# A recommender's last 128 samples in whole pairs, and projections by 64-row matmuls side by side

**Profiler page.** One profiled execution on the slowest core, in us unless ns is written; L12 is line 12 of the kernel. 1 busy time (PEld: TensorE's weight loads), 2 busy tenths in 40 slices (PEclk: granted clock), 3 DMA queues, 4 the chain that ended last, 5 costly groups with the idle time before them and its releaser, 6 DMA issues.

```text
span 156.2 us, 3910 instructions
## 1 busy us (share of the span) xinstructions
PE 117.6 (75%) x1578; PEld 90.2 (58%) x1578; DVE 58.9 (38%) x137; ACT 39.2 (25%) x117; POOL 101.7 (65%) x112
## 2 busy tenths in 40 slices
PE   0569979868988655988378649779554989999683
PEld 0433345435557545977267539777443878778671
DVE  1382354232326452144235511265441134464031
ACT  3001332223253331013233401113530121153012
POOL 5677777777777777777777777777777777500000
PEclk9999999999999996599975855999995599996999
DMA  4997645453593244323323343333345312100400
GB/s 113 277 211 136 173 68 76 52 53 39 42 204 29 32 42 81 25 27 31 30 23 32 29 82 32 27 31 26 32 37 83 26 25 33 27 7 4 63 2 5
DMA packets 11546, 9.23 MB, mean 59 GB/s; under 512 B 3263, under 2 KB 9000, under 8 KB 11528
## 3 DMA queue, kind: packets, MB, share of 16 engines
q0 software_dynamic: 3328, 3.41, 24.7%
q1 hardware_dynamic: 7399, 4.51, 13.7%
q10 hardware_dynamic: 800, 1.05, 2.2%
HBM read 7.98 MB, written 0.00 MB: 51 GB/s over the span
## 4 chain that ended last, share of the span: by engine, by line
POOL 32%; DMA 25%; PE 24%; issue 12%; DVE 2%; ACT 1%; SPq 1%; POOLq 1%
POOL emb L348 29%; DMA emb<-in_L_rec_tables_dram,index 19%; PE ps_h L627 8%; PE ps_h L667 4%; PE ps_h L680 3%; PE ps_t L594 3%; POOL emb_split L357 3%; DMA rows<-in_L_rec_top_w_dram 3%; DMA emb_split<-in_L_rec_tables_dram,index_split 2%; PE ps_g L646 2%; PE ps_p L611 2%; PE ps_p L606 2%; DMA inter<-dots 1%; SPq L286 1%; POOLq L156 1%
## 5 line engine op out<-in xcount | busy, mean ns | idle before, releaser
L348 POOL DMA_INDIRECT emb<-in_L_rec_tables_dram,index x94 | 90.0, 957 | 30.0 <-issue 24.4
L503 DVE TENSOR_TENSOR feats<-ps_p,cols 128x256 f32<-128x256 f32 (+1 forms) x57 | 27.0, 474 | 55.1 <-PE ps_p L606 51.0
L606 PE MATMUL ps_p<-embT,wp 128*128 128x128 f32 x188 | 34.0, 312 | 0.1
L594 PE MATMUL ps_t<-ident,emb 128*128 128x128 f32 x47 | 16.2, 344 | 23.6 <-DMA emb<-in_L_rec_tables_dram,index 20.5
L606 PEld LDWEIGHTS ps_p<-embT,wp 128*128 128x128 f32 x188 | 29.6, 224 | 3.1 <-issue 2.6
L390 ACT COPY embT<-ps_t 128x128 f32<-128x128 f32 (+1 forms) x57 | 15.0, 264 | 52.5 <-PE ps_t L594 52.0
L594 PEld LDWEIGHTS ps_t<-ident,emb 128*128 128x128 f32 x47 | 7.2, 154 | 31.2 <-DMA emb<-in_L_rec_tables_dram,index 24.6
L667 PE MATMUL ps_h<-inter,wt 128*128 128x128 f32 (+1 forms) x128 | 20.2, 315 | 1.2 <-DMA inter<-dots 1.2
L667 PEld LDWEIGHTS ps_h<-inter,wt 128*128 128x128 f32 (+1 forms) x128 | 18.9, 228 | 1.7 <-DMA inter<-dots 1.5
L646 PE MATMUL ps_g<-feats 128*32 128x27 f32 x1024 | 14.0, 203 | 2.1 <-issue 1.7
L516 DVE COPY dots<-ps_g 32x216 f32<-32x216 f32 x32 | 11.9, 372 | 8.7 <-PE ps_g L646 8.1
(11 more groups left out here) (41 smaller groups left out, 63.7 us busy)
## 6 DMA issues: line engine op xcount, KB each, us to landing
emb<-in_L_rec_tables_dram,index POOLq DMA_INDIRECT x94, 3.4
wp<-in_L_rec_proj_w_dram SPq DMA_DIRECT2D x2, 416.0 KB, 6.2
num<-in_r_num_dram ACTq DMA_DIRECT2D x1, 512.0 KB, 4.1
wb<-in_L_rec_bot_w_dram ACTq DMA_DIRECT2D x1, 512.0 KB, 5.4
wb<-in_L_rec_bot_w_dram SPq DMA_DIRECT2D x1, 512.0 KB, 7.8
wt0n<-in_L_rec_top_w_dram SPq DMA_DIRECT2D x1, 512.0 KB, 4.8
wt<-in_L_rec_top_w_dram SPq DMA_DIRECT2D x1, 512.0 KB, 5.3
inter<-dots SPq DMA_DIRECT2D x8, 64.0 KB, 2.7
```

Source lines behind the costliest of these rows:

```text
L348: nc.gpsimd.indirect_dma_start(emb[:, f, :], None, table_rows, bass.IndirectOffsetOnAxis(ap=index[:, t, f:f + 1].bitcast(u32), axis=0),).t ...
L503: nc.vector.tensor_tensor(by_sample(t)[:, :, qs, 2 * j + 1:2 * j + 3], ps_p[k % 2][:, :, 0:QUAD * count].rearrange("p f (g q) -> p g q f", ...
L594: nc.tensor.transpose(ps_t[0:rows_k, :], src, ident[:]).then_inc(emb_transposed, 1)
L606: last = nc.tensor.matmul(ps_p[k % 2][:, f, :], wp[:, 2 * j + f, :], embT[:, k % 2, :], start=True, stop=True)
```

**Starting point.**

| | before |
|---|---|
| time, median of 3 runs (lowest to highest) | 158.92 us (158.14 to 161.0) |
| profiled execution: its time, its span | 157.96 us, 156.2 us |
| TensorE matmuls busy, count | 117.6 us (75%), 1578 |
| VectorE busy | 58.9 us (38%) |
| ScalarE busy | 39.2 us (25%) |
| GpSimd busy | 101.7 us (65%), 104 gathers among it |
| mean granted TensorE clock | 0.902 |
| chain that ended last: GpSimd, DMA, TensorE, issue | 32%, 25%, 24%, 12% |

**Reference program.**

```python
x = num
for w, b in bot:                       # 256 -> 512 -> 256 -> 128
    x = leaky(x @ w + b)
emb = vmap(lambda t, i: t[i], in_axes=(0, 1))(tables, cat)      # 26 tables of 25000 x 64
sp = einsum('fbe,fep->fbp', emb, proj_w) + proj_b[:, None, :]   # 64 -> 128
feats = concatenate([x[None], sp], axis=0).transpose(1, 0, 2)
dots = einsum('bne,bme->bnm', feats, feats)
out = concatenate([dots[:, triu[0], triu[1]], num], axis=1)     # 351 + 256
for w, b in top[:-1]:                  # 607 -> 512 -> 256
    out = leaky(out @ w + b)
out = sigmoid(out @ w + b)             # 256 -> 1
```

**Change tried.** The last tile takes 13 whole pairs like the others, so there are 52 steps instead of 57, still with 104 gathers. Its four dot groups all come behind its last step, and the top steps of tile 2 are placed anew between its steps. The weights are no longer padded: each pair's weights lie in the two halves of the partitions, and the two matmuls of a pair read 64 partitions each and write two PSUM banks. The two banks are now one buffer, so a projection waits for the feature write of the pair before, where it waited for that of the pair before that. The zero fills, the split indices and the tiles of the split go.

```diff
-    SPLIT = 5
-    WHOLE = PAIRS - SPLIT
-    STEPS = [(t, j, None) for t in range(TILES) for j in range(PAIRS if t < TILES - 1 else WHOLE)]
-    STEPS += [(TILES - 1, j, h) for h in range(2) for j in range(WHOLE, PAIRS)]
+    STEPS = [(t, j) for t in range(TILES) for j in range(PAIRS)]
...
         return {0: (("dots", u, 1),), 1: (("dots", u, 2),), 2: (("dots", u, 3),),
-                5: (("top0", u, 0),), 7: (("top0", u, 1),), 9: (("top0", u, 2),), 11: (("top0", u, 3),),
-                13: (("top1", u, 0),), 14: (("dots", t, 0),), 15: (("dots", t, 1),)}
+                5: (("top0", u, 0),), 6: (("top0", u, 1),), 8: (("top0", u, 2),), 9: (("top0", u, 3),),
+                11: (("top1", u, 0),)}
...
-        wp = sb("wp", [P, NF, P])
-        wp_odd = sb("wp_odd", [EMB, SPLIT, P])
+        wp = sb("wp", [P, PAIRS, P])
...
-        ps_p = [pb(f"ps_p{i}", [P, 4, P])[:, 0:2, :] for i in range(2)]
+        ps_p = pb("ps_p", [P, 2, 4, P])[:, :, 0, :]
...
             def project_pair(k):
...
-                if k >= 2:
-                    pe.wait_ge(feats_placed, k - 1)
-                if half == 0 and j == WHOLE:
-                    pe.wait_ge(odd_loaded, 16)
+                if k >= 1:
+                    pe.wait_ge(feats_placed, k)
                 for f in range(2):
-                    if half is None:
-
-                        last = nc.tensor.matmul(ps_p[k % 2][:, f, :], wp[:, 2 * j + f, :], embT[:, k % 2, :],
-                                                start=True, stop=True)
-                    else:
-
-                        weights = wp[0:EMB, 2 * j, :] if f == 0 else wp_odd[:, j - WHOLE, :]
-                        last = nc.tensor.matmul(ps_p[k % 2][:, f, 0:P // 2], weights,
-                                                embT[0:EMB, k % 2, P // 2 * f:P // 2 * f + P // 2],
-                                                start=True, stop=True)
+                    part = slice(EMB * f, EMB * f + EMB)
+                    last = nc.tensor.matmul(ps_p[:, f, :], wp[part, j, :], embT[part, k % 2, :],
+                                            start=True, stop=True)
...
-                if group in (0, GROUPS // 2):
-                    pe.wait_ge(feats_placed, steps_done(t, group))
+                if group == 0:
+                    pe.wait_ge(feats_placed, PAIRS * (t + 1))
                     pe.wait_ge(x_placed, t + 1)
...
-            for group in range(OWN, GROUPS):
+            for group in range(GROUPS):
                 dot_group(TILES - 1, group)
```

More of the change, by code:

```diff
@@ L121, in last_plan @@
         return {0: (("dots", u, 1),), 1: (("dots", u, 2),), 2: (("dots", u, 3),),
-                5: (("top0", u, 0),), 7: (("top0", u, 1),), 9: (("top0", u, 2),), 11: (("top0", u, 3),),
-                13: (("top1", u, 0),), 14: (("dots", t, 0),), 15: (("dots", t, 1),)}
+                5: (("top0", u, 0),), 6: (("top0", u, 1),), 8: (("top0", u, 2),), 9: (("top0", u, 3),),
+                11: (("top1", u, 0),)}
     PLANS = [{}] + [whole_plan(t) for t in range(1, TILES - 1)] + [last_plan(TILES - 1)]
-    OWN = 2
     def projected_at(k):
@@ L171, in recommender_kernel @@
         index = sb("index", [P, TILES, NF], i32)
[L173 to L176, removed]
         ident = sb("ident", [P, P])
@@ L196, in recommender_kernel @@
         emb = sb("emb", [P, NF, EMB])
-        emb_split = sb("emb_split", [P, 2 * SPLIT, EMB])
         embT = sb("embT", [P, 2, P])
@@ L220, in recommender_kernel @@
         index_ready = sem("index_ready")
-        split_loaded = sem("split_loaded")
-        split_ready = sem("split_ready")
         num_loaded = sem("num_loaded")
@@ L228, in recommender_kernel @@
         proj_loaded = sem("proj_loaded")
-        odd_loaded = sem("odd_loaded")
         top0_loaded = sem("top0_loaded")
@@ L235, in recommender_kernel @@
         ident_ready = sem("ident_ready")
-        wp_padded_low = sem("wp_padded_low")
-        wp_padded_high = sem("wp_padded_high")
         wt0_zeroed = sem("wt0_zeroed")
@@ L242, in recommender_kernel @@
         gathered = [sem(f"gathered{j}") for j in range(PAIRS)]
-        gathered_split = [sem(f"gathered_split{u}") for u in range(2 * SPLIT)]
         num_transposed = sem("num_transposed")
@@ L289, in _ @@
             even_odd = proj_w.rearrange("(j two) e p -> two e j p", two=2)
-            wp_pairs = wp[:].rearrange("q (j two) p -> q j two p", two=2)
             for half in range(2):
-                sp.dma_start(wp_pairs[EMB * half:EMB * half + EMB, :, half, :],
-                             even_odd[half]).then_inc(proj_loaded, 16)
+                sp.dma_start(wp[EMB * half:EMB * half + EMB, :, :], even_odd[half]).then_inc(proj_loaded, 16)
             sp.dma_start(wb1[:], bot_w1.rearrange("(c p) h -> p c h", p=P)).then_inc(bot1_loaded, 16)
@@ L300, in _ @@
                          ).then_inc(top0_num_loaded, 16)
[L301 to L305, removed]
             sp.wait_ge(wt0_zeroed, 1)
@@ L310, in _ @@
             sp.dma_start(wt1[:], top_w1.rearrange("(c p) h -> p c h", p=P)).then_inc(top1_loaded, 16)
-            sp.dma_start(wp_odd[:], even_odd[1][:, WHOLE:PAIRS, :]).then_inc(odd_loaded, 16)
             for t in range(TILES):
@@ L334, in _ @@
                                     pattern=[[-1, P]], channel_multiplier=1).then_inc(ident_ready, 1)
-            wp_pairs = wp[:].rearrange("q (j two) p -> q j two p", two=2)
             pool.wait_ge(ident_ready, 1)
-            nc.gpsimd.memset(wp_pairs[EMB:P, :, 0, :], 0.0).then_inc(wp_padded_low, 1)
-            pool.wait_ge(wp_padded_low, 1)
-            for t, j, half in STEPS:
-                if half is None:
[L342 to L351, removed]
-                else:
[L353 to L356, removed]
+            for t, j in STEPS:
+                if j == 0 and t < 2:
+                    pool.wait_ge(index_ready, t + 1)
+                if t > 0:
+                    pool.wait_ge(emb_transposed, PAIRS * (t - 1) + j + 1)
+                for f in (2 * j, 2 * j + 1):
                     nc.gpsimd.indirect_dma_start(
-                        emb_split[:, u, :], None, table_rows,
-                        bass.IndirectOffsetOnAxis(ap=index_split[:, half, i:i + 1].bitcast(u32), axis=0),
-                    ).then_inc(gathered_split[u], 16)
+                        emb[:, f, :], None, table_rows,
+                        bass.IndirectOffsetOnAxis(ap=index[:, t, f:f + 1].bitcast(u32), axis=0),
+                    ).then_inc(gathered[j], 16)
         @block.scalar
@@ L388, in place_emb @@
                     act.wait_ge(projected, k - 1)
-                rows_k = P if STEPS[k][2] is None else EMB
-                nc.scalar.copy(embT[0:rows_k, k % 2, :], ps_t[0:rows_k, :]).then_inc(emb_placed, 1)
+                nc.scalar.copy(embT[:, k % 2, :], ps_t[:, :]).then_inc(emb_placed, 1)
             def place_dots(t, group):
@@ L423, in _ @@
                 bottom(h, "bot0", h)
-            for k, (t, j, half) in enumerate(STEPS):
+            for k, (t, j) in enumerate(STEPS):
                 if t > 0 and k == PAIRS * t:
@@ L471, in _ @@
             finish_index(index[:, 0, :], wrapped[:, 0, :], first_row[:]).then_inc(index_ready, 1)
-            wp_pairs = wp[:].rearrange("q (j two) p -> q j two p", two=2)
-            nc.vector.memset(wp_pairs[0:EMB, :, 1, :], 0.0).then_inc(wp_padded_high, 1)
             dve.wait_ge(cols_transposed, 1)
@@ L485, in _ @@
                          first_row[:].unsqueeze(1).broadcast_to([P, TILES - 1, NF])).then_inc(index_ready, 1)
[L487 to L494, removed]
             def place_feats(k):
-                t, j, half = STEPS[k]
+                t, j = STEPS[k]
                 dve.wait_ge(projected, k + 1)
@@ L500, in place_feats @@
                     dve.wait_ge(dots_done, GROUPS * (t - 1))
-                qs = slice(0, QUADS) if half is None else slice(QUADS // 2 * half, QUADS // 2 * (half + 1))
-                count = qs.stop - qs.start
                 nc.vector.tensor_tensor(
-                    by_sample(t)[:, :, qs, 2 * j + 1:2 * j + 3],
-                    ps_p[k % 2][:, :, 0:QUAD * count].rearrange("p f (g q) -> p g q f", g=QUAD),
-                    cols[:, 2 * j:2 * j + 2].unsqueeze(1).unsqueeze(1).broadcast_to([P, QUAD, count, 2]),
+                    by_sample(t)[:, :, :, 2 * j + 1:2 * j + 3],
+                    ps_p[:, :, :].rearrange("p f (g q) -> p g q f", g=QUAD),
+                    cols[:, 2 * j:2 * j + 2].unsqueeze(1).unsqueeze(1).broadcast_to([P, QUAD, QUADS, 2]),
                     ALU.add).then_inc(feats_placed, 1)
@@ L561, in _ @@
                     bottom(H0 // P + H1 // P, xbot[:])
-                if k == WHOLE:
-                    split_indices()
                 for what, u, i in behind(k):
@@ L580, in transpose_pair @@
             def transpose_pair(k):
[L581 to L588, removed]
+                t, j = STEPS[k]
+                pe.wait_ge(gathered[j], 32 * (t + 1))
                 if k > 0:
```

(23 more changed lines are left out.)

**Effect.** The edit cost 2.9% of the run time.

The kernel after took 163.08 us (median of four, 162.05 to 164.9) against 158.53 us for the kernel before (157.47 to 161.0). The ratio is 1.0289 with a 95% interval of 1.0185 to 1.0392. It was timed a second time beside the experiments: 162.25 us (161.4 to 163.43), ratio 1.0243 (1.0128 to 1.0358). So it is slower, by 2.9% in the first timing and 2.4% in the second. Ratios, their intervals and the ranges of the clock leave out the executions more than 1.5% above the fastest of their kernel, medians and the lowest and highest times do not.

The account below looks back on a forecast made before the run. GpSimd's row gathers were taken to bound the kernel where the change acts. Dots starting 0.3 us earlier and two more groups at 1.81 us gave net +1.5 us: 158.9 + 1.5 = 160.4 us, range 158.6 to 163.8.

Parts of the forecast that it names:

- the likeliest case: Whole kernel: 160.4 us, from the relayout's start 1.5 us later; within 2% had chance 0.70.
- its upper end: Whole kernel: 163.8 us, top of the range; the case of a slower clock in the dots gave 163.3 us.
- The step that failed: Dots behind the last gathered row: four groups instead of two take 1.81 us more, with banks freed in time.
- the forecast of the relayout: Relayout behind the last dots: starts net 1.5 us later than 143.74 us, with the top network behind it unchanged.
- The start of the last dots: After the last gather: transpose, two serial projections, feature writes and hops; dots start about 140.8 us, 0.3 us earlier.
- No gain inside the tiles: Inside the tiles: halved projection matmul time and the lost second buffer both vanish while TensorE waits for rows.
- The strongest way to a slower kernel: At the end: clock falls to its lower level, four dot groups take 2.9 us more, giving 163.3 us.
- Unchanged start: Kernel start: nothing taken off for the zero fills that the change drops.

Follow-up runs that it names:

- second profile: Profiled execution of the unaltered kernel after in its second timing, beside the experiments: 161.4 us, span 159.4 us; that timing's ratio to the kernel before 1.0243.

**Why the prediction was right in its range and missed the likeliest case.**

The prediction was 160.4 us, a little slower but within 2%, with a range of 158.6 to 163.8 us. Measured were 163.08 and 162.25 us: inside the range, above the likeliest case, and by the ratios (1.029 and 1.024) slower by over 2%, to which it had given a chance of 0.28; the intervals (from 1.013 to 1.039) reach below 2%. That the range held is in part luck: its upper end stood for a slower clock in the dots, and what came was mostly a gap within them that the prediction did not have.

**The main cause.** The four dot groups of the last 128 samples now run in one burst behind the last gathered row. The relayout behind them starts 3.2 us later in the profile of 161.4 us, which is all that this execution lost: the burst starts 0.2 us later and is 3.0 us longer. It takes 4.84 us there and 5.70 us in the profile of 164.9 us, against 1.81 us for the two groups that stood there before, and 1.21 or 1.76 us of it TensorE stands still in the middle. With this part of the change alone (whole pairs, padded weights and both buffers kept) the kernel is already 1.4% slower (interval 0.2 to 2.6%), with the relayout 2.45 us later. With half of these matmuls left out of the kernel after, the gap disappears and the relayout starts 2.2 us earlier.

**The step that failed.** The prediction counted two more groups as 1.81 us more. The matmuls' own time was sized well: 4.84 - 1.81 - 1.21 = 1.82 us more in one profile, 5.70 - 1.81 - 1.76 = 2.13 us in the other. The gap was not in the sum. Of the 1.7 us by which the forecast of the relayout fell short (1.5 us later, against 3.2), the gap is 1.2 us, and 0.5 us is the start of the dots, told below. The sum took groups as additive, and 128 matmuls in a row had run without a gap (1.81 us for 128). The profile shows each float32 matmul of the kernel as two records, 64 for a group. The gap stands behind the 203rd of the burst's 256 records in three profiles of two kernels, and behind the 169th in a kernel with some 72 more TensorE instructions ahead of it. In each of these four profiles a packet of instructions starts during the burst, 1.4 to 2.4 us behind its first matmul, takes 0.93 to 1.44 us, and the matmuls go on 1.44 to 1.48 us behind its end. So the gap belongs to the instruction stream: a long run of tiny matmuls is used up faster than instructions arrive. The Trainium skill, in "Runtime: NRT & Kernel Launch", section "Instruction fetch mechanics", says that instructions come in blocks of 16 KiB, 256 of them, and that the fetch is mostly hidden. The block size agrees with the page of the profile (12 packets of that queue carried 0.20 MB); that the fetch is mostly hidden does not hold in this burst, where 1.21 to 2.30 us of it show, and the measurement decides.

**The start of the last dots.** The prediction had the dots start 0.3 us earlier than before, near 140.8 us, through a chain of transpose, two projections in series over one buffer, and two feature writes. They started at 141.27 and 141.47 us, 0.5 to 0.7 us later than forecast, so this step failed too. The chain is the right one: the second projection waits 0.78 us for the feature write. It is longer than said because projections at the lower clock take 0.80 us each where 0.4 was assumed, and TensorE came to the last transpose late, behind top matmuls that took 2.07 us. With two buffers and padding, and the same pairs, the dots started at 140.29 us.

**No gain inside the tiles.** The prediction said that a shorter projection and the lost second buffer would vanish in the wait for rows. In the whole pairs they did: a gather starts every 1.29 us where it was 1.28 us, and the last is issued no later. The projection was hardly shorter anyway (0.05 us a pair, last section). In the split tail of the kernel before the lost buffer would not have vanished, as below.

**The clock.** The strongest way to a slower kernel was named as a fall of the granted clock, at a price of 2.9 us in the dots. It did fall, from means of 0.868 to 0.903 over the span to 0.82 to 0.84. But the price was sized wrongly: it took the 1.81 us of two groups for a time at the upper level and the ratio of 1.8 from larger matmuls. The granted clock over these 1.81 us was 0.64; 128 such matmuls took 1.93 us at the lower level throughout, and 203 took 2.97 us there against 2.09 us at the upper, a ratio of 1.4. Nor did these 0.9 us lengthen the dots, since at the upper level TensorE used up its instructions sooner and waited 2.30 us in place of 1.21 us: the whole burst took 5.05 us with these 203 at the upper level and 4.84 us with them at the lower. The price came elsewhere and not in every execution: in the slower profile 28 top matmuls behind the relayout ran 5.97 us in place of 3.50 us, in the other they ran 3.52 us. They ran 5.34 us also in the profile with whole pairs alone, with padding and both buffers.

**Unchanged start.** Nothing was taken off for the zero fills that fell away. The last gather was issued 0.35 to 0.45 us earlier, so at most that was missed, and it did not reach the end.

What stays open: the change as a whole costs 1.0 to 1.5 points more than the whole pairs alone, with intervals that overlap. Series waits over one buffer (the dots start 1.0 us later) and the lower clock are both seen in it; adding TensorE work to the last tile did not hold the clock up and so did not part them. The 64-row projections with one buffer cost more alone (4.3%) than with whole pairs, because the split tail had barely kept pace with the rows (2.60 us for two half steps, against 2.5 us for their two gathers), and one buffer alone breaks that (2.96 us for two half steps at the upper clock, and a kernel 3.0% slower). Whole pairs undo part of that damage: their last dots start at 141.27 us, where those of the two kernels with a split tail and one buffer start at 153.09 and 149.78 us. That it is by the five steps fewer is argued and was not put on its own.

**What to carry to other kernels.**

Before moving work behind the last transfer, count its instructions too: a few hundred tiny matmuls in a row can outrun their own instruction fetch (256 in a row stood still for 1.2 to 2.3 us, 128 did not), and time per group from a short run is not the time of a long one. Where an engine is barely as fast as what feeds it (2.60 against 2.5 us here), a second buffer is worth far more than its wait in isolation: without it the same steps took 2.96 us, and the lateness adds up from step to step. Two halves of a change are not additive when one of them removes the pressure under which the other hurts: measure each alone and both together.

**What the runs showed that was not expected.**

Two 64-row matmuls side by side hardly beat two padded 128-row ones. The timelines of one pair at the upper clock, transpose, projection and what comes next, first the kernel before, then the kernel after (second profile):

```profile
110.63 0.33 PE L594 MATMUL ps_t<-ident,emb 128*128 128x128 f32 x1 [1.17 <-DMA emb<-in_L_rec_tables_dram,index]
110.80 0.62 PE L606 MATMUL ps_p<-embT,wp 128*128 128x128 f32 x4
111.35 0.72 PE L646 MATMUL ps_g<-feats 128*32 128x27 f32 x60
```

```profile
112.42 0.33 PE L523 MATMUL ps_t<-ident,emb 128*128 128x128 f32 x1
112.67 0.49 PE L532 MATMUL ps_p<-embT,wp 64*128 64x128 f32 x4
113.09 0.82 PE L566 MATMUL ps_g<-feats 128*32 128x27 f32 x64
```

The projection is shorter (0.49 against 0.62 us, and 0.42 against 0.55 us to the next start), but it starts 0.25 us behind the transpose where it started 0.17 us behind. From transpose to next work it is 0.67 against 0.72 us, a gain of 0.05 us. The Trainium skill, "TensorEngine Tiling (Array Packing)", section "Key Properties", says that changing the tiling mode drains the engine. The later start after a full-size transpose agrees with that; no run here changed the mode alone.

The change from padded to 64-row projections moved the clock by itself. With one buffer and the split tile in both kernels, padded 128-row matmuls had mean clocks of 0.863 to 0.884 and 64-row ones 0.802 to 0.813. From 84 to 112 us, ahead of the steps in which their last tiles differ, the three profiles with padding show 0.82 to 0.87 and the five without it 0.73 to 0.78. The zeros of the padding were work without a result, and the engine kept a higher clock with them; why is not shown. The Trainium skill, "TensorE: Matmul & The Clock Gate", section "What's actually happening", says that the clock follows how busy TensorE has lately been. The busy shares of these profiles do not show it: from 84 to 112 us they are 75 to 77% with padding and 78 to 80% without, and a lower clock itself lengthens the matmuls.
